# The attention stage of a fused kernel: six row transfers a unit instead of 24, steps taken off GpSimd, copies put on ScalarE, and a buffer of its own for the weighted sums

## The chip, the cores and the metric

The kernel runs on one core of a Trainium2 chip, as one program. A core has TensorE (PE, matrix products into PSUM), VectorE (DVE), ScalarE (ACT), GpSimd (POOL) and SyncE (SP, which here issues every DMA), each with its own queue; they meet only at semaphores. The metric is the device time of one execution in microseconds (us), lower is better; the median of several executions is compared. The element type is float32 at the boundary.

## The reference

Two layers run over x of shape (4, 512, 64, 64), seen as 4 images of 512 channels by 4096 columns. The first is a normalised Mamba block. The change touches only the second, with the image as the sequence axis of length 4 and the column as the batch:

```python
t = _to_tokens(x)                                   # (4, 4096, 512)
t = t + _L1_attn_ref(_ln_t(t), Wq, bq, Wk, bk, Wv, bv, Wo, bo, temperature)
t = t + _L1_ffn_ref(_ln_t(t), weight, bias)

# _L1_attn_ref: n = 4 images, 8 heads of 64 features
q = jax.nn.sigmoid(query @ Wq + bq); k = jax.nn.sigmoid(query @ Wk + bk); v = query @ Wv + bv
sink_incoming    = 1.0 / (_dot(q + EPS, k.sum(axis=2) + EPS) + EPS)
source_outgoing  = 1.0 / (_dot(k + EPS, q.sum(axis=2) + EPS) + EPS)
conserved_sink   = _dot(q + EPS, (k * source_outgoing[..., None]).sum(axis=2) + EPS) + EPS
conserved_source = clip(_dot(k + EPS, (q * sink_incoming[..., None]).sum(axis=2) + EPS) + EPS, -1, 1)
source_competition = softmax(conserved_source / temperature) * c
out = (q @ (k^T (v * source_competition))) * sink_incoming * sigmoid(conserved_sink)
return query + (out @ Wo + bo)

# _L1_ffn_ref
y = x @ (sign(W - mean(W)) * mean(|W|)) + bias
return _ste(y, round(clip(y, -1, 1) * 7) / 7)       # _ste(y, z) = y + (z - y)
```

With only 4 tokens, the kernel never forms the 64 by 64 matrices: it takes the 16 dots q(n).k(s) of every head, turns them into 16 weights, and adds up weighted v.

## The kernel before

**Layout.** A unit is 128 columns of all four images: a tile is 128 partitions x 4 channel groups x 512 (four images of 128). There are 32 units. `attention_stage` writes each engine's order out by hand: one `body(i, j, first, more, more2)` for every engine, called for i = 0..31, where the bodies 2 to 28 are a loop of three bodies at a time (three X buffers). Body i works on three units at once: it finishes the attention of unit i, makes q, k, v and the dots of unit i+1, normalises unit i+2, and runs the feed-forward layer of unit i-1.

**TensorE in a body**, in order: the q, k, v products `qkv(i, 0..11)` (12 of them, each 3 x 4 matmuls of 512 columns, since every operand is split into a high and a low part), and between them `chain(i, 0..4)` (small matmuls on `gs`, the rows of dots and sums, which give the weights), `mean_of` (means for the two normalisations), `ffn(i, 0..3)`, and `spread_w(i, c, part)`, which spreads the weights over partitions into two PSUM banks `wb`. Then `feature_sums`, and `outp(i, o)` with `dots(i + 1, ...)` in turn, four times.

**VectorE**: the elementwise part of the chain, `weigh` (wb times v, 16 products a unit, then half of a pairwise sum), `products` (q times k, 16 a unit, two buffers), `centre`, `scaleA`, the splits into high and low parts, the sigmoids' affine part (0.5 tanh + 0.5), `quantise` (3 passes) and `residual`. **ScalarE**: all evictions of q, k, v and y from PSUM, squares, Ln and Exp for the reciprocal deviation `rs`, tanh and exp of the chain, and the copies of `sums` and dots out of PSUM. **GpSimd**: `scaled` (xf times rs), `add_up` (second half of the pairwise sums, into `up`), `finish` (three passes of the straight-through step and the residual for each channel group) and `prepareA` (X += qn). **SyncE**: `load`, `rows_of_sums`, `store`, `rows_of_dots`.

**Shared memory.** qn and xf_hi lie at the same addresses, and so do xf and xf_lo; `up = xf`. So `add_up` of a unit may not write before the feed-forward matmuls have read xf_lo (lines 1907 on make GpSimd wait for them), and `centreA`, which writes qn, waits for the same.

**The rows.** `rows_of_dots` moves 16 blocks of 8 rows x 128 from `raw_dots` (which is a_half) into `gs`, each by a DMA of its own, and `rows_of_sums` moves 8 more. `chain(i+1, 0)` on TensorE waits for all 24 (`ROWS = PAIR + 2 * NB`).

In the rows of the profile, a_pr are the PSUM banks of the products, a_bc that of the chain, a_bg that of the dots, a_bs of the sums, a_wb of the spread weights, a_bl of the means; a_l is l2 or l1, a_prd the products or squares, a_t is t2.

## Time and profile before

| what | value |
|---|---|
| time, median of 3 runs | 11915.04 us (11900.67 to 11917.81) |
| the profiled execution | 11920.75 us, of it 11919.0 us span |
| granted TensorE clock, mean over the span | 0.905 |
| busy, share of the span | PE 79%, PEld 33%, DVE 83%, ACT 54%, POOL 72% |
| attention loop, window 8667 to 11674 us, granted clock | 0.89 |
| DMA in the attention stage, window 8800 to 11700 us | 21 GB/s mean |

The profiled execution lasted 1.71 us longer than its span, and 5.7 us longer than the median of the runs. The page cuts the span into 40 slices of 298 us: from slice 29 on (about 8400 us) GpSimd's digit falls from 8 to between 2 and 4 and the DMA's share to 0. That is where the Mamba stage ends and the attention stage begins; nothing before that border is touched by the change. Within the attention stage the timeline repeats body by body, so one body can be read row by row.

### The profile page before, as it was taken

What the parts mean: (1) busy time and instruction counts of PE and PEld (TensorE: products, weight loads), DVE (VectorE), ACT (ScalarE), POOL (GpSimd) and SP (SyncE); (2) the same over time, 40 slices, a digit from 0 to 9 for tenths busy, and PEclk for the clock granted to TensorE, in tenths of its full rate; (3) what the DMA queues carried; (4) which work ended last, traced back from release to release, by engine and by line L of the source; (5) the groups of instructions that cost most, each with busy time, mean ns of one, the idle gap of its engine ahead of it and who ended that gap; (6) DMA issues with size and microseconds to landing.
All of it is one profiled execution on the core that took longest, in us unless ns stands there. A gap on an engine that the chain in (4) does not pass through costs nothing. (4 is left out here: it accounts for less than half of the span.)

```text
span 11919.0 us, 126100 instructions
## 1 busy us (share of the span) xinstructions
PE 9461.0 (79%) x28836; PEld 3888.7 (33%) x28836; DVE 9850.7 (83%) x9198; ACT 6443.9 (54%) x10026; POOL 8539.5 (72%) x4310
## 2 busy tenths in 40 slices
PE   3888888888888888888888888887677878788876
PEld 1222222222222222222222222222444555445543
DVE  5989899999999989989898999897577776767675
ACT  3776667767677766767766677675222222222221
POOL 2898888888888988888888888887234443344334
PEclk8899999999999999999999999998898898888887
DMA  5333443343433344333334433333100000000000
GB/s 163 91 95 91 105 101 88 99 98 94 104 99 97 87 99 104 98 93 98 93 94 106 101 88 99 98 94 78 43 23 23 19 20 22 23 23 19 19 23 15
DMA packets 530006, 902.24 MB, mean 76 GB/s; under 512 B 70008, under 2 KB 208416, under 8 KB 527008
## 3 DMA queue, kind: packets, MB, share of 16 engines
q1 hardware_dynamic: 529184, 893.10, 29.5%
q8 instruction: 294, 4.82, 0.2%
q14 instruction: 528, 4.33, 0.1%
HBM read 545.76 MB, written 75.50 MB: 52 GB/s over the span
## 5 line engine op out<-in xcount | busy, mean ns | idle before, releaser
L956 POOL TENSOR_TENSOR hc<-h,cq 128x1024 f32<-128x1024 f32 x2048 | 4802.7, 2362 | 786.9 <-DVE h L814 624.6
L704 ACT ACTIVATE dA<-dt,A 128x512 f32<-128x512 f32 x4096 | 2781.9, 687 | 2335.6 <-DVE h L814 2294.3
L814 DVE TENSOR_TENSOR_SCAN h<-dA,state,dbx 128x512 f32<-128x512 f32 x3072 | 3732.5, 1266 | 277.4 <-ACT dA L704 274.6
L564 PE MATMUL yp<-hc,both 128*64 128x512 f32 x8192 | 2251.0, 645 | 966.4 <-POOL hc L956 965.6
L796 DVE TENSOR_TENSOR dbx<-u,bB 128x1024 f32<-128x1024 f32 x1536 | 1872.0, 1219 | 357.6 <-PE bB L554 215.1
L814 DVE TENSOR_TENSOR_SCAN h<-dA,state,dbp 128x512 f32<-128x512 f32 x1024 | 1255.6, 1268 | 91.6 <-POOL dbp L946 91.6
L946 POOL TENSOR_TENSOR dbp<-u,bq 128x1024 f32<-128x1024 f32 x512 | 1207.7, 2359 | 153.9 <-DVE h L814 95.6
L554 PE MATMUL bB<-dbc,sel 128*128 128x512 f32 x2048 | 1296.7, 718 | 3.3 <-DVE dbx L796 3.3
L564 PEld LDWEIGHTS yp<-hc,both 128*64 128x64 f32 x8192 | 451.7, 139 | 2543.6 <-POOL hc L956 1650.2
L1873 POOL TENSOR_TENSOR a_xf<-a_xf,a_rs 128x2048 f32<-128x2048 f32 x32 | 145.6, 4550 | 1249.9 <-ACT a_rs L1481 1249.9
L468 PE MATMUL bP<-xc,w_xp 128*128 128x512 f32 x512 | 368.1, 859 | 482.2 <-ACT xc L660 482.2
L1888 POOL TENSOR_TENSOR a_half<-a_l 128x256 f32<-128x256 f32 x256 | 187.0, 730 | 754.7 <-PE a_pr L1282 524.5
L554 PEld LDWEIGHTS bB<-dbc,sel 128*128 128x128 f32 x2048 | 334.9, 205 | 923.3 <-issue 733.5
L1741 DVE TENSOR_TENSOR a_l<-a_wb,a_v 128x512 f32<-128x512 f32 x512 | 329.2, 684 | 340.0 <-POOL a_half L1888 162.6
L1666 DVE TENSOR_TENSOR a_prd<-a_q,a_k 128x512 f32<-128x512 f32 x512 | 581.7, 1196 | 7.3 <-PE a_bg L1346 6.7
L1282 PE MATMUL a_pr<-a_xf,a_wo 128*128 128x512 f32 x1024 | 505.5, 639 | 6.2 <-POOL a_xf L1890 6.2
L704 ACT ACT_TABLE_LOAD x382 | 490.1, 1283 | 6.7
L468 PE MATMUL bP<-xn,w_tap 128*128 128x512 f32 x1024 | 468.4, 600 | 15.5 <-ACT xn L648 9.9
L468 PE MATMUL bQ<-xn,w_tap 128*128 128x512 f32 x1024 | 460.5, 592 | 1.0 <-ACT sq L642 1.0
L1519 ACT ACTIVATE a_half<-a_bg 128x512 f32<-128x512 f32 x32 | 19.2, 600 | 775.9 <-PE a_bg L1346 775.9
L1502 ACT ACTIVATE a_v<-a_pr,a_bv 128x512 f32<-128x512 f32 x128 | 88.1, 688 | 609.3 <-PE a_pr L1303 502.1
L710 ACT ACTIVATE state<-h 128x2 f32 (+1 forms) x2047 | 388.9, 190 | 0.0
(246 smaller groups left out, 15668.1 us busy)
## 6 DMA issues: line engine op xcount, KB each, us to landing
cq<-cd SPq DMA_DIRECT2D x1024, 256.0 KB, 4.0
bq<-cd SPq DMA_DIRECT2D x1024, 128.0 KB, 4.3
dt<-dt SPq DMA_DIRECT2D x512, 256.0 KB, 4.4
u<-u SPq DMA_DIRECT2D x512, 256.0 KB, 4.8
xs<-in_x_dram SPq DMA_DIRECT2D x16, 2048.0 KB, 7.8
xn<-in_x_dram SPq DMA_DIRECT2D x32, 1024.0 KB, 5.5
xr<-in_x_dram SPq DMA_DIRECT2D x32, 1024.0 KB, 5.4
x<-xr SPq DMA_DIRECT2D x32, 1024.0 KB, 5.7
```

The lines of the kernel that those rows point to most:

```text
L468: ins = mm(bank[:, :], w, v, start=(a == 0), stop=(a == last))
L554: mm(bB[kk % 2][:, :], k["sel"][:, kk, :], dbc[q][:, :], start=True, stop=True).then_inc(B_ready, 1)
L564: ins = mm(yp[m * HALF:(m + 1) * HALF, s % 2, :], k["both"][:, :], hc[s % HR][:, m, :], start=False, stop=(s >= NS - 2))
L704: A(dA[:, m, :], dt2[q][:, s % 2, m, :], ACT.Exp, scale=k["A"][:, s % 2 * NM + m, s // 2:s // 2 + 1]).then_inc(dA_ready, 1)
L710: A(kept[:, s % 2, :, s // 2:s // 2 + 1], h[s % HR][:, :, T - 1:T], ACT.Copy).then_inc(st_saved, 1)
L796: tt(dbx[b][:, :, :], u2[ch % 2][:, s % 2, :, :], bB[s // 2 % 2][:, :].unsqueeze(1).broadcast_to([P, NM, T]), ALU.mult).then_inc(dbx_ready, 1)
L814: nc.vector.tensor_tensor_scan(h[s % HR][:, m, :], dA[:, m, :], src[:, m, :], start, ALU.mult, ALU.add).then_inc(scan_done, 1)
L946: tt(dbp[:, :, :], u2[q][:, s % 2, :, :], bq[:, a, :].unsqueeze(1).broadcast_to([P, NM, T]), ALU.mult).then_inc(dbp_ready, 1)
L956: tt(hc[s % HR][:, :, :], h[s % HR][:, :, :], cq[part % 2][:, kk % CPAIRS, :].unsqueeze(1).broadcast_to([P, NM, T]), ALU.mult).then_inc(hc ...
L1282: ins = mm(bank, wt, mv, start=(a == 0), stop=(a == last))
L1666: ins = tt(prd[:, x % 2, a, :].rearrange("p (s t) -> p s t", s=NB), q[:, c, n * W:(n + 1) * W].unsqueeze(1).broadcast_to([P, NB, W]), kx[: ...
L1741: tt(l2[:, n % 2, :], wb[n % 2][:, :], v[:, c, :], ALU.mult).then_inc(wb_free, 1)
```

## The change

- **Rows.** `rows_of_sums` moves each strip by one DMA, `rows_of_dots` each image's 8 x 4 x 128 values by one, so a unit has 6 row DMAs, not 24 (`ROWS = NB + 2`). Row r of `gs` now means (n, h, s), not (n, s, h), and the masks follow.
- **GpSimd.** `scaled` is gone; VectorE has `scaleB` instead. `finish` has one pass for each channel group (y += t2), not three: the quantised value is stored as it is, without y + (z - y). `prepareA` runs as four instructions of one channel group.
- **ScalarE** gets the two sigmoids' affine part and the high parts of qn and xf (`high_partA`, `high_partB`); VectorE keeps the low parts (`low_partA`, `low_partB`).
- **Buffers.** `up` has a buffer of its own; `qd` is gone, and y is quantised in place. GpSimd's wait for the feed-forward matmuls is gone.
- **Order.** On TensorE every `spread_w` stands one place earlier. On VectorE `weigh(1)` stands ahead of `centreA` and `quantise`; `scaleB` ahead of `chain(3)`; `low_partB` behind `chain(4)`. On GpSimd `finish(0)` and `finish(1)` stand behind `add_up(2)`.

```diff
@@ rows_of_sums, rows_of_dots (SyncE)
                 for frm in (0, STRIP):
-                    for n in range(NB):
-                        sp.dma_start(gs[frm + n * HEADS:frm + (n + 1) * HEADS, 1, :],
-                                     sums[frm:frm + HEADS, n * W:(n + 1) * W]).then_inc(gs_ld, 16)
+                    sp.dma_start(gs[frm:frm + STRIP, 1, :],
+                                 sums[frm:frm + HEADS, :].rearrange("h (n t) -> h n t", n=NB)).then_inc(gs_ld, 16)
...
                 for n in range(NB):
-                    for s in range(NB):
-                        a = (n * NB + s) * HEADS
-                        sp.dma_start(gs[a:a + HEADS, 0, :],
-                                     raw_dots[n * STRIP:n * STRIP + HEADS, s * W:(s + 1) * W]).then_inc(gs_ld, 16)
+                    sp.dma_start(gs[n * STRIP:(n + 1) * STRIP, 0, :],
+                                 raw_dots[n * STRIP:n * STRIP + HEADS, :].rearrange("h (s t) -> h s t", s=NB)).then_inc(gs_ld, 16)
@@ body (TensorE)
-                if not first:
-                    for o in range(3):
-                        ffn(i, o)
                 spread_w(i, 0, 0)
                 if not first:
+                    ffn(i, 0)
+                    ffn(i, 1)
+                spread_w(i, 0, 1)
+                if not first:
+                    ffn(i, 2)
                     ffn(i, 3)
-                spread_w(i, 0, 1)
+                spread_w(i, 1, 0)
...
-                nxt(7, {2: (1, 0)})
-                nxt(8, {1: (1, 1), 3: (2, 0)})
-                nxt(9, {2: (2, 1)})
-                nxt(10, {1: (3, 0), 3: (3, 1)})
+                nxt(7, {2: (1, 1)})
+                nxt(8, {1: (2, 0), 3: (2, 1)})
+                nxt(9, {2: (3, 0)})
+                nxt(10, {1: (3, 1)})
@@ ScalarE
+            def sigmoid(dst, done):
+
+                A(dst[:, :, :], dst[:, :, :], ACT.Copy, scale=0.5, bias=0.5).then_inc(done, 1)
+
+            def high_partA(U):
+
+                if not (isinstance(U, int) and U == 0):
+                    for a in (QKV - 2, QKV - 1):
+                        b, no = at("q", U - 2, a)
+                        act.wait_ge(pr_ready[b], no + 1)
+                act.wait_ge(qn_ready, U + 1)
+                A(qn_hi[:, :, :], qn[:, :, :], ACT.Copy).then_inc(hi_ready, 1)
@@ VectorE
+            def scaleB(u):
+                dve.wait_ge(rsb, u + 1)
+                tt(xf[:, :, :], xf[:, :, :], rs[:, :].unsqueeze(1).broadcast_to([P, KT, T]), ALU.mult)\
+                    .then_inc(xf_ready, 1)
@@ GpSimd
-                tt(X[j][:, :, :], X[j][:, :, :], qn[:, :, :], ALU.add).then_inc(r1_ready, 1)
+                for c in range(KT):
+                    tt(X[j][:, c, :], X[j][:, c, :], qn[:, c, :], ALU.add).then_inc(r1_ready, 1)
...
-                step = 2 * KT * u + 2 * o
-                tt(qd[:, o, :], qd[:, o, :], y[:, o, :], ALU.subtract).then_inc(ste_step, 1)
-                pool.wait_ge(ste_step, step + 1)
-                tt(qd[:, o, :], y[:, o, :], qd[:, o, :], ALU.add).then_inc(ste_step, 1)
-                pool.wait_ge(ste_step, step + 2)
-                tt(qd[:, o, :], t2[:, o, :], qd[:, o, :], ALU.add).then_inc(res_ready, 1)
+                tt(y[:, o, :], t2[:, o, :], y[:, o, :], ALU.add).then_inc(res_ready, 1)
...
-                if not first:
-                    scaled(i - 1)
-                    for o in (2, 3):
-                        b, no = at("f", i, o)
-                        pool.wait_ge(pr_ready[b], no + 1)
```

VectorE in body 1, from the maximum of the chain to the weights ws, before:

```order
L1700 TENSOR_TENSOR a_mx<-a_z,a_mx 128x128
L1703 SCALAR_TENSOR_TENSOR a_csk<-a_al,a_rec 128x128
L1656 TENSOR_SCALAR a_q<-a_q 128x2048
L1707 SCALAR_TENSOR_TENSOR a_w<-a_gs,a_e 128x128
L1709 RECIPROCAL a_mx<-a_bc 128x128
L1711 TENSOR_TENSOR a_w<-a_csk,a_w 128x128
L1714 TENSOR_TENSOR a_z<-a_w,a_mx 128x128
L1718 TENSOR_SCALAR a_wp<-a_z 128x128
L1720 TENSOR_TENSOR a_w<-a_z,a_wp 128x128
L1722 TENSOR_SCALAR a_wp<-a_w 128x128
L1724 TENSOR_TENSOR a_wp<-a_w,a_wp 128x128
L1628 TENSOR_SCALAR a_xf_hi<-a_xf 128x2048
```

and the same place after:

```order
L1736 TENSOR_TENSOR a_mx<-a_z,a_mx 128x128
L1739 SCALAR_TENSOR_TENSOR a_csk<-a_al,a_rec 128x128
L1687 TENSOR_TENSOR a_xf<-a_xf,a_rs 128x2048
L1743 SCALAR_TENSOR_TENSOR a_w<-a_gs,a_e 128x128
L1745 RECIPROCAL a_mx<-a_bc 128x128
L1747 TENSOR_TENSOR a_w<-a_csk,a_w 128x128
L1750 TENSOR_TENSOR a_z<-a_w,a_mx 128x128
L1754 TENSOR_SCALAR a_wp<-a_z 128x128
L1756 TENSOR_TENSOR a_w<-a_z,a_wp 128x128
L1758 TENSOR_SCALAR a_wp<-a_w 128x128
L1760 TENSOR_TENSOR a_wp<-a_w,a_wp 128x128
L1764 TENSOR_SCALAR a_ws<-a_bc 96x512
```

The affine step on q has given its place to the scaling of xf, and the last row is already ws, because neither part of xf's split stands ahead of it any more.

VectorE in body 1, around the quantising, before (a_l<-a_wb,a_v is weigh):

```order
L1741 TENSOR_TENSOR a_l<-a_wb,a_v 128x512 x2
L1746 TENSOR_TENSOR a_half<-a_l 128x256
L1612 TENSOR_TENSOR a_qn<-a_X,a_bl 128x2048
L1763 TENSOR_SCALAR a_qd<-a_y 128x2048
L1765 TENSOR_SCALAR a_qd<-a_qd 128x2048
L1767 TENSOR_SCALAR a_qd<-a_qd 128x2048
L1741 TENSOR_TENSOR a_l<-a_wb,a_v 128x512 x2
L1746 TENSOR_TENSOR a_half<-a_l 128x256
L1741 TENSOR_TENSOR a_l<-a_wb,a_v 128x512 x2
L1746 TENSOR_TENSOR a_half<-a_l 128x256
L1656 TENSOR_SCALAR a_k<-a_k 128x2048
```

and after:

```order
L1777 TENSOR_TENSOR a_l<-a_wb,a_v 128x512 x2
L1782 TENSOR_TENSOR a_half<-a_l 128x256
L1777 TENSOR_TENSOR a_l<-a_wb,a_v 128x512 x2
L1782 TENSOR_TENSOR a_half<-a_l 128x256
L1656 TENSOR_TENSOR a_qn<-a_X,a_bl 128x2048
L1798 TENSOR_SCALAR a_y<-a_y 128x2048
L1800 TENSOR_SCALAR a_y<-a_y 128x2048
L1802 TENSOR_SCALAR a_y<-a_y 128x2048
L1777 TENSOR_TENSOR a_l<-a_wb,a_v 128x512 x2
L1782 TENSOR_TENSOR a_half<-a_l 128x256
```

Eight of the 16 weighings now stand ahead of the centring and the three quantising passes (before it was four), and the affine step on k has left the engine.

## Rows read from the trace of the kernel before

**Rows 1.** The page's 40 slices: GpSimd's busy tenths.

```profile
POOL 2898888888888988888888888887234443344334
```

**Rows 2.** Windows view of the loop; timeline of ScalarE, the dots' copy, 28 bodies apart.

```profile
8667.00:11674.00 3007.00, 2413.46 (x10416) 1503.82 (x10416) 2123.07 (x2352) 678.25 (x840) 1226.50 (x1064) 0.89 0.08 21
...
8667.25 0.60 ACT L1519 ACTIVATE a_half<-a_bg 128x512 f32<-128x512 f32 x1 [25.59 <-PE a_bg L1346]
...
11674.74 0.60 ACT L1519 ACTIVATE a_half<-a_bg 128x512 f32<-128x512 f32 x1 [25.25 <-PE a_bg L1346]
```

**Rows 3.** Timeline (start, length in us) of a body's start; last, from the waits.

```profile
10172.39 0.60 ACT L1519 ACTIVATE a_half<-a_bg 128x512 f32<-128x512 f32 x1 [25.59 <-PE a_bg L1346]
10173.02 10.70 SPq L1242 DMA_DIRECT2D a_gs<-a_half  x16
...
10177.85 1.09 PE L1303 MATMUL a_pr<-a_qn_lo,a_wq_hi 128*128 128x512 f32 x4
...
10184.84 3.79 PE L1282 MATMUL a_bc<-a_gs,a_masks 128*128 128x128 f32 x16 [5.91 <-DMA a_gs<-a_half]
...
PE a_bc L1282 <- DMA a_gs<-a_half: 112.3, 19, 6.0
```

**Rows 4.** Timeline: the same matmuls one body later, behind the loop's branch.

```profile
10292.28 1.95 PE L1282 MATMUL a_bc<-a_gs,a_masks 128*128 128x128 f32 x16
```

**Rows 5.** Timeline of the chain's maximum and exponent; last, the same in body 31.

```profile
10198.48 4.55 POOL L1873 TENSOR_TENSOR a_xf<-a_xf,a_rs 128x2048 f32<-128x2048 f32 x1 [40.38 <-ACT a_rs L1481]
10198.94 4.24 DVE L1700 TENSOR_TENSOR a_mx<-a_z,a_mx 128x128 f32<-128x128 f32 x1
...
10203.21 0.31 ACT L1537 ACTIVATE a_e<-a_mx 128x128 f32<-128x128 f32 x1 [4.23 <-DVE a_mx L1700]
...
10207.37 0.84 PE L1282 MATMUL a_bc<-a_wp,a_gather 128*96 128x128 bf16 x12 [0.45 <-DVE a_wp L1724]
...
11794.11 0.29 DVE L1700 TENSOR_TENSOR a_mx<-a_z,a_mx 128x128 f32<-128x128 f32 x1
```

**Rows 6.** Timeline from the third quantising pass to the feature sums.

```profile
10226.56 1.23 DVE L1767 TENSOR_SCALAR a_qd<-a_qd 128x2048 f32<-128x2048 f32 x1
...
10228.44 0.40 PE L1386 MATMUL a_wb<-a_ws,a_spread 96*128 96x128 bf16 x4 [3.78 <-DVE a_l L1741]
...
10246.60 0.62 PE L1334 MATMUL a_bs<-a_q,a_put 128*32 128x512 f32 x1
```

**Rows 7.** Timeline of the body's end; last, the chain view's piece for the dots.

```profile
10255.52 2.49 DVE L1634 TENSOR_TENSOR a_qn<-a_qn,a_rs 128x2048 f32<-128x2048 f32 x1
10257.93 1.75 DVE L1666 TENSOR_TENSOR a_prd<-a_q,a_k 128x512 f32<-128x512 f32 x1
...
10260.76 4.94 POOL L1878 TENSOR_TENSOR a_X<-a_X,a_qn 128x2048 f32<-128x2048 f32 x1
10261.27 4.98 DVE L1666 TENSOR_TENSOR a_prd<-a_q,a_k 128x512 f32<-128x512 f32 x1
...
10270.89 2.49 DVE L1666 TENSOR_TENSOR a_prd<-a_q,a_k 128x512 f32<-128x512 f32 x4
...
10278.12 1.00 PE a_bg L1346 x8
```

**Rows 8.** Groups, 8800 to 11700 us: busy us, mean ns | idle before, releasers.

```profile
L1628 DVE TENSOR_SCALAR a_xf_hi<-a_xf 128x2048 fp32r<-128x2048 f32 x27 | 33.0, 1221 | 0.0
L1630 DVE TENSOR_TENSOR a_xf_lo<-a_xf,a_xf_hi 128x2048 fp32r<-128x2048 f32 x27 | 61.9, 2292 | 0.9
...
L1470 ACT ACTIVATE a_prd<-a_qn 128x2048 f32<-128x2048 f32 x27 | 51.2, 1897 | 0.1
...
L1888 POOL TENSOR_TENSOR a_half<-a_l 128x256 f32<-128x256 f32 x216 | 157.8, 731 | 615.0 <-PE a_pr L1282 458.4 <-DVE a_l L1741 156.6
```

**Rows 9.** Timeline of the end: the first of GpSimd's last 12 passes; the store.

```profile
11897.87 1.26 POOL L1896 TENSOR_TENSOR a_qd<-a_qd,a_y 128x512 f32<-128x512 f32 x1 [18.73 <-DVE a_qd L1767]
...
11913.54 2.31 SPq L1249 DMA_DIRECT2D out_dram<-a_qd  x4
```

More of the change, by code:

```diff
@@ L1541, in body @@
                         ffn(i, o)
+                if more:
+                    q_half(i, 0)
+                    sigmoid(q, q_ready)
                 nxt(7)
@@ L1567, in _ @@
                 qkv(-1, a)
+            for a0, dst, done in ((0, q, q_ready), (KT, kx, k_ready)):
+                q_half(-1, a0)
+                sigmoid(dst, done)
             squareA(1)
             rstdA(1)
+            high_partA(1)
             take_sums(0)
@@ L1778, in body @@
                 chain(i, 2)
-                if more:
-                    sigmoid(i, 0, q, q_ready)
+                if not first:
+                    scaleB(i - 1)
                 chain(i, 3)
+                chain(i, 4)
                 if not first:
-                    splitB(i - 1)
-                chain(i, 4)
+                    low_partB(i - 1)
                 if more2:
@@ L1789, in body @@
                 weigh(i, 0)
+                weigh(i, 1)
                 if more2:
@@ L1793, in body @@
                     quantise(i)
-                weigh(i, 1)
-                if more:
-                    sigmoid(i, KT, kx, k_ready)
                 weigh(i, 2)
```

107 lines of the change are left out of this document (54 added, 53 removed).

## The prediction, made before the result was known

> **What bounds the kernel now.** The slices come first: GpSimd's digits fall to between 2 and 4 where the attention stage begins [rows 1], and the change touches nothing to the left of that. Then the timeline of ScalarE: the copy of the dots comes once in a body, and 28 bodies take 11674.74 - 8667.25 = 3007.5 us, so 107.4 us each [rows 2]. In that stretch PE is busy 2413 of 3007 us, DVE 2123, ACT 678, POOL 1227. No engine is full: the body is a ring of hand-overs, and what counts is who waits for whom at each. So I follow one body on the timeline, the one from 10172.39 (dots copied) to 10279.12 (dots of the next done, 10278.12 + 1.00) [rows 3, 7], and take the others to be like it. Four places in it can move.
>
> **Place 1, the rows of the dots.** The copy ends at 10172.99, SyncE issues 16 DMAs in 10.70 us (0.67 each), and TensorE, which had finished its second q product at 10178.94, stands still for 5.91 us until the rows are there at 10184.84 [rows 3]. This happens in 19 of 27 bodies, 112.3 us in all. In the others, behind the loop's branch, the first chain matmuls start at 10292.28, 13.2 us after the dots, held by TensorE itself. They take 1.95 us there and 3.79 us after the idle stretch [rows 3, 4]: the lower clock level after idling costs 1.84 us more. With four DMAs the last is issued at 10173.02 + 4 x 0.67 = 10175.7. The last of the 16 was on its way for 10184.84 - 10183.72 = 1.1 us at least; for a DMA of 32 rows I bound the trip by 1.1 and four times that, 4.4, so the rows land between 10176.8 and 10180.1. Nearest to the row is 1.1, since the 128 rows are the same as before. TensorE is then not held, and the matmuls end at 10178.94 + 1.95 = 10180.9, not 10188.6: 7.7 us, in 19 of 27 bodies, **5.4 us a body**; with 4.4 it is 4.6.
>
> **Place 2, the chain.** GpSimd's scaling of xf runs for 4.55 us from 10198.48, and VectorE's 128x128 maximum beside it takes 4.24 us; where GpSimd does not run, in body 31, the same takes 0.29 [rows 5]. The exponent, and with it chain 3 on TensorE, waits for that. After the change the maximum ends at 10199.2, the exponent at 10199.6, and chain 3 runs behind the product that TensorE has in hand, from 10200.7 to 10201.2. But the scaling stands on VectorE ahead of chain 3's elementwise part: 2.4 us, the length of the same operation for qn [rows 7], from 10199.8 to 10202.2. The part behind it took 2.8 us (10204.44 to 10207.22), so chain 4 starts at 10205.1, not 10207.37 [rows 5]: 2.3 us, with a new wait of about 1 us on TensorE (its next product ends at 10204.0). Then come one product (2.85), ffn (4 x 1.87), the mean and three spreads where there were two (0.46 more): the eighth product starts at about 10218.6 instead of 10219.85. The low part of xf is done at 10209.0 (2.29 [rows 8]), just as the first ffn may start; the high part, now on ScalarE, 1.90 us like the square of the same size [rows 8], runs from 10202.2 and is hidden under chain 3's part.
>
> **Place 3, weighing and quantising.** GpSimd's adds wait 458.4 us in 27 bodies, 17 us in each, for the ffn matmuls, because up lies on xf [rows 8]. That wait goes. It was mostly beside TensorE's ffn, and what comes late next is VectorE: behind 10218.6 the second half of weigh(1) waits for its spread inside the eighth product (ends 10221.0), 1.75 us; centring 2.29; quantising 3 x 1.25, to 10228.8; one weighing, and TensorE gets its next bank free at 10229.5. Before, it stood still until 10228.44 [rows 6]. So the stall stays, about 4 us long, but fewer steps are left behind it: a spread (1.1), two products with a spread (3.3 and 0.9), the wait for weigh(3), 4.7 for the rest. That wait depends on how far GpSimd's two finish passes (1.26 to 1.28 each [rows 9]) hold up VectorE's sum of squares (1.9): the feature sums start between 10241.8 and 10243.1, not 10246.60 [rows 6]. That is 3.5 to 4.8 us, places 2 and 3 together, and I take **4.1**. ScalarE's two sigmoid copies (1.90 each) are here: k's stands ahead of the eviction of the ninth product, done at 10229.6, and TensorE needs that bank at 10233.9, so 4.3 us of cover.
>
> **Place 4, the products beside GpSimd.** Four q-times-k products that nobody disturbs take 2.49 us, 0.62 each; beside GpSimd's 128x512 passes one takes 1.75, and beside prepareA (4.94 us) one takes 4.98 [rows 7]. The four behind scaleA took from 10258.01 to 10266.86, 8.85 us. After the change the finish passes are over by then, and prepareA starts as soon as qn is scaled, in four pieces, so each product meets one piece: 4 x 1.75 = 7.0 us, **1.85 us** less. The bounds are 2.5 (no meeting) and 8.85. That ScalarE makes qn's high part takes 1.2 us from VectorE behind it (xf's takes 1.22 [rows 8]), which is worth nothing: the third output product covers it. The rest, 12.25 us to 10279.1, stays.
>
> A rule to weigh here. A product beside GpSimd takes 1.75 us [rows 7]. The Trainium skill (SBUF — State Buffer, Who interferes with whom) says that the port pair shared by VectorE and GpSimd is held for a whole instruction and the other engine is fully blocked. By that a product would cost 0.68 + 1.28 = 1.96 us, four 7.8, and the sum would save 0.8 us a body less, 24 us in all. The row says 1.75, and I go by it.
>
> **The sum.** A body saves 5.4 + 4.1 + 1.85 = 11.4 us. Bodies 1 to 30: 342. Body 0 has no ffn and no scaling, only place 1 and a little of place 4: 8. Body 31: its chain waited longer for the rows (7.4 us off), its weighing was held by GpSimd's passes, about 10 us: 17. The end: GpSimd's 12 passes from 11897.87 until the store at 11913.54, 15.7 us, become 4, 5.3 us [rows 9]; scaling on VectorE is 2.2 shorter, and the high part on ScalarE 0.7 longer: 12. Before body 0, the two moved sigmoids and splits nearly cancel: 0. In all 379: 11920.75 - 379 = 11542 us for an execution like the profiled one, which lay 5.7 us above the median of the runs; for the median **11536 us**. With the bounds (place 1: 2 to 5.4, places 2 and 3: 2.5 to 5.5, place 4: 0 to 4) a body saves 5 to 15 us.
>
> **The rivals.**
> - **VectorE takes the place back.** It has one large step more in the chain (2.4), and if weighing, centring and quantising in their new order leave TensorE waiting as long as before, places 2 to 4 give nothing: 30 x 5.4 + 37 = 199, 11716 us. For it speaks that the 4 us stall stays; against it, that 3.9 us of a single maximum and four passes of 1.2 us leave VectorE. Chance 0.13.
> - **More than I count.** The idle stretches shrink, so the lower clock level goes too (1.84 us at one place [rows 3, 4]), and products meet GpSimd less: 15 us a body, 30 x 15 + 37 = 487, 11428 us. Chance 0.16.
> - **ScalarE becomes the queue.** Four copies of 1.90 us stand ahead of evictions. If all were exposed, 7.6 us a body: 11.4 - 7.6 = 3.8, so 151 in all, 11764 us. Against it: the covers above, and ACT is busy 678 of 3007 us. Chance 0.06.
> - **Slower: the four row DMAs go one after another.** One DMA reads 8 partitions. A DMA of 8 rows takes 0.67 to issue and 1.1 on its way, 1.77 [rows 3]; if one of 32 rows took four times that, 7.1, and the next only began then, the rows would land 28.4 us after SyncE's start, at 10201.4, 16.6 us later than now, and 15.8 later behind the loop's branch: 16.3 on the mean, less 6 from places 2 to 4: 10.3 x 30 = 309 slower, less 37: 12187 us. It decides from about 4.5 us a DMA on. Against it: 16 DMAs of the same kind landed within 1.1 us of the last issue's end, so they overlap. Chance 0.03.
> - **My forecast**, 11536, with its own range of 11450 to 11640. Chance 0.62.
>
> **How the numbers follow.** Range 11430 to 11690: it holds the forecast's case with its bounds and most of the one above; outside are VectorE's, ScalarE's and the slow DMAs' cases, 0.2 together. Faster by over 0.2% (24 us, about what a measurement of this kernel can tell from none): 0.95; the same 0.02; slower 0.03.
>
> **What would show it.** A body of 96 us. Place 1: no wait of chain 0 for the DMA, and its 16 matmuls in 1.95. Place 2: the maximum at 0.29 and chain 4 waiting for VectorE about 1 us. Place 3: a wait of spread_w for a weighing of about 4 us left, GpSimd's adds no longer waiting for a_pr. Place 4: four products in 7 us and no single one near 5. I am wrong if chain 0 still waits for the rows, if ScalarE's evictions of v come late, or if the wait in place 3 is much over 4 us.

## The result, and the profile after

The changed kernel takes 11400.01 us (median of 4 runs, 11398.33 to 11409.0) against 11916.42 us before (4 runs, 11900.67 to 11920.19): a ratio of 0.9571, with a 95% interval from 0.9554 to 0.9587. It is faster by 516 us where 379 were forecast; 11400 lies 136 us under the forecast and 30 us below the range. The rival "more than I count" (15 us a body, 11428 us) is the one that came nearest.

First the same view as [rows 2]: the copy of the dots 28 bodies apart, and the stretch between.

```profile
8640.07 0.60 ACT L1545 ACTIVATE a_half<-a_bg 128x512 f32<-128x512 f32 x1 [15.70 <-PE a_bg L1344]
...
11210.54 0.60 ACT L1545 ACTIVATE a_half<-a_bg 128x512 f32<-128x512 f32 x1 [15.66 <-PE a_bg L1344]
```

The windows view of it (length; then busy us and count for PE, weight loads, DVE, ACT, POOL; granted clock, DMA share, GB/s):

```profile
8640.00:11210.00 2570.00, 2293.20 (x10416) 1427.78 (x10416) 1848.17 (x2268) 888.16 (x952) 781.04 (x896) 0.94 0.09 25
```

A body takes (11210.54 - 8640.07) / 28 = 91.8 us, not 107.4 and not the 96 forecast. The two rows say more than their lengths. Both hold the same 10416 matmuls, but PE was busy 2413.46 us in them before and 2293.20 us now: 86.2 against 81.9 us a body. So of the 15.6 us saved, 11.3 are idle time of TensorE (21.2 down to 9.9) and **4.3 are matmuls that run faster**, with the mean granted clock up from 0.89 to 0.94. My sum of 11.4 us was a sum of waits, with about 1.2 us of clock in it (1.84 us in two bodies of three).

The start of a body, as [rows 3] showed it (timeline: start, length, engine; "SPq" is SyncE issuing):

```profile
9925.65 0.60 ACT L1545 ACTIVATE a_half<-a_bg 128x512 f32<-128x512 f32 x1 [17.21 <-PE a_bg L1344]
9926.28 2.89 SPq L1240 DMA_DIRECT2D a_gs<-a_half  x4
...
9931.11 1.09 PE L1301 MATMUL a_pr<-a_qn_lo,a_wq_hi 128*128 128x512 f32 x4
9932.04 1.95 PE L1280 MATMUL a_bc<-a_gs,a_masks 128*128 128x128 f32 x16
```

Four transfers are issued in 2.89 us, chain 0 starts behind TensorE's own product without a wait, and its 16 matmuls take 1.95 us as behind the branch before [rows 4].

What TensorE waits for now (waits view, 8800 to 11200 us, 26 bodies: us in total, times, longest):

```profile
PE a_wb L1384 <- DVE a_l L1777: 101.8, 35, 3.9
PE a_bg L1344 <- DVE a_prd L1702: 84.2, 54, 2.3
PE a_pr L1301 <- issue: 35.2, 16, 2.7
PE a_bc L1280 <- DVE a_wp L1760: 22.9, 26, 1.0
PE a_bl L1287 <- DVE a_l L1633: 18.3, 26, 0.7
```

The wait for the DMA [rows 3] and the one for the exponent [rows 5] are gone from it. Left are the weighing stall (3.8 us once a body), the products, the loop's branch ("issue"), about 0.9 us for the weights at chain 4, and 0.7 us for a mean. Around the weighing stall, and then at the four products that [rows 7] showed:

```profile
9139.62 1.09 PE L1301 MATMUL a_pr<-a_qn_lo,a_wv_hi 128*128 128x512 f32 x4
9144.53 1.21 PE L1384 MATMUL a_wb<-a_ws,a_spread 96*128 96x128 bf16 x8 [3.82 <-DVE a_l L1777]
9145.50 2.05 PE L1301 MATMUL a_pr<-a_qn_hi,a_wv_hi 128*128 128x512 f32 x4
9147.35 1.91 PE L1301 MATMUL a_pr<-a_qn_hi,a_wv_lo 128*128 128x512 f32 x4
...
9997.96 5.71 DVE L1702 TENSOR_TENSOR a_prd<-a_q,a_k 128x512 f32<-128x512 f32 x4
...
9998.12 6.67 POOL L1906 TENSOR_TENSOR a_X<-a_X,a_qn 128x512 f32<-128x512 f32 x4 [9.31 <-DVE a_qn L1678]
```

Behind the 3.82 us of standing still, spreads take 1.21 instead of 0.62 and products 2.05 and 1.91 instead of 1.18 and 1.09: that is TensorE at the lower of its two levels (1.2 of 2.4 GHz; the granted clock reads 0.50 from 9144.5 to 9149.5 us). The products take 5.71 us, not 7.0: VectorE has started the first 0.16 us before GpSimd's first piece, so it is not held up, and only the other three meet a piece.

The end of the program, as in [rows 9], is 4.92 us of four adds and then the store:

```profile
11396.85 4.92 POOL L1923 TENSOR_TENSOR a_y<-a_t,a_y 128x512 f32<-128x512 f32 x4 [48.82 <-DVE a_y L1802]
```

### The profile page after: what moved, and what is told of

It is laid out like the page before. It is cut to its first block and busy times, and to the rows that moved or that the text cites. A ratio compares the mean times of both kernels' runs of the same rounds, so it can differ in the third digit from the quotient of the medians.

```text
span 11407.3 us, 125234 instructions
## 1 busy us (share of the span) xinstructions
PE 9321.1 (82%) x28836; PEld 3801.1 (33%) x28836; DVE 9541.7 (84%) x9102; ACT 6683.6 (59%) x10154; POOL 8037.8 (70%) x4118
## 5 line engine op out<-in xcount | busy, mean ns | idle before, releaser
L1280 PE MATMUL a_pr<-a_up,a_wo 128*128 128x512 f32 x1024 | 507.8, 642 | 4.9 <-POOL a_up L1918 4.9
L1702 DVE TENSOR_TENSOR a_prd<-a_q,a_k 128x512 f32<-128x512 f32 x512 | 498.9, 1034 | 7.9 <-PE a_bg L1344 7.9
L1906 POOL TENSOR_TENSOR a_X<-a_X,a_qn 128x512 f32<-128x512 f32 x128 | 215.7, 1713 | 391.4 <-DVE a_qn L1678 391.4
L559 PE MATMUL yp<-xc,ddiag 128*128 128x512 f32 x512 | 328.3, 777 | 35.6 <-DVE yg L826 35.0
L468 PEld LDWEIGHTS bP<-xc,w_xp 128*128 128x128 f32 x512 | 113.3, 245 | 679.1 <-ACT xc L659 512.5
```

Source lines behind the costliest of these rows:

```text
L468: ins = mm(bank[:, :], w, v, start=(a == 0), stop=(a == last))
L1280: ins = mm(bank, wt, mv, start=(a == 0), stop=(a == last))
L1702: ins = tt(prd[:, x % 2, a, :].rearrange("p (s t) -> p s t", s=NB), q[:, c, n * W:(n + 1) * W].unsqueeze(1).broadcast_to([P, NB, W]), kx[: ...
```

## The experiments

The questions were: which edit carries the gain, and which of my terms hid the 136 us. Theory A: the shortfall is TensorE's clock level behind long waits, which I had counted once. Rivals: contention with GpSimd was under-priced, or a wait that I had called covered was not. In each comparison the kernel before was timed too (11909 to 11913 us); "against the change" below is against 11400 us. The 95% interval of a median of four runs reaches some 18 us to either side, so a difference of under 20 us is not told from none. In the diffs, "..." stands for hunks that are left out.

**u_rows24.** The changed kernel with the 24 row DMAs.

```diff
-                    sp.dma_start(gs[n * STRIP:(n + 1) * STRIP, 0, :],
-                                 raw_dots[n * STRIP:n * STRIP + HEADS, :].rearrange("h (s t) -> h s t", s=NB)).then_inc(gs_ld, 16)
+                    for s in range(NB):
+                        a = (n * NB + s) * HEADS
+                        sp.dma_start(gs[a:a + HEADS, 0, :],
+                                     raw_dots[n * STRIP:n * STRIP + HEADS, s * W:(s + 1) * W]).then_inc(gs_ld, 16)
... (the sums' strips and the masks go back likewise)
```

> The changed kernel with its rows moved by 24 transfers again (and the order of rows in the masks that goes with them). My first place, as forecast: 5.4 us of each of 30 bodies and some 7.5 more in the last one, so 11400 + 170 = 11570 us, and TensorE's first chain waits for a DMA again, 6 to 7 us later after the copy of the dots than now (6.4 us). Rival, the rows only hid behind other late work and something else is now due just before: under +60 us (below 11460).

Measured: 11583.48 us (ratio 0.9726, 0.971 to 0.9742), 183 us against the change. Its waits have the DMA's row again:

```profile
PE a_bc L1283 <- DMA a_gs<-a_half: 104.7, 21, 5.9
```

Place 1 holds, in its size too.

**b_rows6.** The kernel before with only the six row DMAs: the same edit the other way round.

> The kernel before with only its rows moved by 6 transfers instead of 24 (and the order of rows in the masks). By my place 1 this is 5.4 us in a body, 7.5 at the end: 11910 - 170 = 11740 us. On the changed kernel the same part is worth 183 us. Theory A: the parts add up, 11715 to 11750. Theory B: in the kernel before GpSimd's scaling and weighted sums are late anyway, so that an earlier chain waits for them: less than 110 us gained, over 11800. Theory C: more than 200 us gained, under 11710, since the late chain also cost something further on.

Measured: 11714.78 us (0.9832, 0.9815 to 0.9848), 197 us less than before (11911.55). Bodies that do not follow the branch fall from about 107 to 99 us (8 us, forecast 7.7), those behind it stay at 106 to 108 (forecast: no gain). The time lies 0.2 us under the lower end of Theory A (the part adds up) and outside Theory C; all else in the change is then worth 11715 - 11400 = 315 us, where my sum had about 200.

**u_scale_pool.** The scaling of xf back on GpSimd.

```diff
 # DVE body
-                if not first:
-                    scaleB(i - 1)
                 chain(i, 3)
 # POOL body
+                if not first:
+                    scaled(i - 1)
                 add_up(i, 0)
... (scaled itself, and the last unit)
```

> The changed kernel with only the scaling of xf back on GpSimd, at the head of a body, and off VectorE. Theory A (the part of my forecast's shortfall at place 2 is TensorE's clock level behind a long wait for e): GpSimd's 4.5 us pass lies across VectorE's steps to e, e comes 1.5 to 3 us later, and in the bodies behind the loop's branch the next products run at 1.9 us instead of 1.1 us: +60 to +110 us, 11460 to 11510. Theory B (the steps on record were right, place 2 is worth 1.25 us in a body, half of it by this edit): +10 to +30 us. Theory C: VectorE is freed of a 2.3 us pass, so no loss or a gain: at or below 11400.

Measured: 11483.14 us (0.9643, 0.9627 to 0.9659), 83 us against the change: theory A. GpSimd's pass takes 4.57 us, the maximum of 128x128 beside it takes 3.54 us and not 0.29 (4.25 behind the branch), and the exponent comes late. In the bodies that do not follow the branch (the loop's first aside) TensorE then waits 2.3 us and stays at full clock (first two rows; 91.8 us a body on the mean against 90.1). In the eight behind the branch it waits 3.0 us, and in seven of them it falls (the other rows; 99.8 us against 96.1):

```profile
9123.14 0.46 PE L1280 MATMUL a_bc<-a_e,a_masks 128*128 128x128 f32 x2 [2.33 <-ACT a_e L1563]
9123.36 1.18 PE L1301 MATMUL a_pr<-a_qn_hi,a_wk_hi 128*128 128x512 f32 x4
...
9222.25 0.77 PE L1280 MATMUL a_bc<-a_e,a_masks 128*128 128x128 f32 x2 [3.04 <-ACT a_e L1563]
9222.67 2.05 PE L1301 MATMUL a_pr<-a_qn_hi,a_wk_hi 128*128 128x512 f32 x4
9224.52 1.91 PE L1301 MATMUL a_pr<-a_qn_hi,a_wk_lo 128*128 128x512 f32 x4
9226.23 1.91 PE L1301 MATMUL a_pr<-a_qn_lo,a_wk_hi 128*128 128x512 f32 x4
```

**d_late_e.** The changed kernel with the exponent made late by VectorE alone (a pass over constants into a buffer that is empty then).

```diff
+                    M4 = masks[:, 0:4, :].rearrange("p a b -> p (a b)").unsqueeze(1).broadcast_to([P, KT, T])
+                    tt(up[:, :, :], M4, M4, ALU.add)
                     tt(mx[:, :], z[:, :], bc[:, 0:W], ALU.max).then_inc(c_step, 1)
```

> The changed kernel with one more pass of VectorE over 2048 columns (2.28 us; it writes a buffer that is empty at that time, from constants, and meets nothing of GpSimd's) ahead of the maximum of the scores, so that e comes later by 2.3 us and nothing else changes. Theory A (a wait of TensorE for e that is long enough takes its clock to the lower level in the bodies behind the loop's branch): +1.5 to 2.3 us in two bodies of three and +4 to +4.5 us in the third, where the next four products show 1.9 us instead of 1.1 us; +80 to +90 us. Theory B (no such step of the clock; the price is the wait): +2 us in each body, +45 to +65 us, and the same price in all bodies.

Measured: 11458.02 us (0.962, 0.9604 to 0.9636), 58 us against the change. Theory B's number. The 2.28 us came out as two waits, 1.3 to 1.7 us for the exponent and 1.5 for the weights (0.6 more than before), and behind neither did the clock fall (the product after each took 1.18 and 1.17). I had expected one long wait. So this run does not contradict the fall behind 3.04 us, but it gives no support either: it shows a plain delay of the chain costing 1.9 us a body, the same behind the branch (2.0) as elsewhere (1.9).

```profile
9215.03 0.46 PE L1280 MATMUL a_bc<-a_e,a_masks 128*128 128x128 f32 x2 [1.28 <-ACT a_e L1563]
9215.25 1.18 PE L1301 MATMUL a_pr<-a_qn_hi,a_wk_hi 128*128 128x512 f32 x4
```

**u_prep_one.** GpSimd's sum of X and qn in one instruction.

```diff
-                for c in range(KT):
-                    tt(X[j][:, c, :], X[j][:, c, :], qn[:, c, :], ALU.add).then_inc(r1_ready, 1)
+                tt(X[j][:, :, :], X[j][:, :, :], qn[:, :, :], ALU.add).then_inc(r1_ready, KT)
```

> The changed kernel with GpSimd's sum of X and qn in one instruction of 2048 columns, not in four of 512. Theory A (pieces help twice: each meets one product, and the first product is through before the first piece starts): the four products of the place go from 5.7 us back to about 8.9, +3.2 us in a body, +95 us, 11495. Theory B, the sum on record (7.0 against 8.85 us): +1.85 us in a body, +55 us, 11455. Theory C, the work as such and not its cut decides: within 15 us of 11400.

Measured: 11407.97 us (0.9585, 0.9569 to 0.9601), 8 us against the change, less than the runs can tell from nothing: theory C, against me and against the step on record. The rows say why.

```profile
9159.25 6.80 DVE L1702 TENSOR_TENSOR a_prd<-a_q,a_k 128x512 f32<-128x512 f32 x4
...
9159.48 4.82 POOL L1905 TENSOR_TENSOR a_X<-a_X,a_qn 128x2048 f32<-128x2048 f32 x1 [8.24 <-DVE a_qn L1678]
```

One product stands through the whole pass (6.80 - 3 x 0.62 = 4.9 us), the other three are free; with pieces three are 1.67 us apart from one to the next, where undisturbed ones are 0.62 apart. That is 6.80 against 5.71 us, and the low part behind it, which meets the fourth piece in the changed kernel (2.69 us), takes 2.27 here. Over both, the cut is worth 9.07 - 8.40 = 0.7 us of VectorE's time: most of the blocked time is only shared out differently. The 8.85 us of [rows 7] had a final pass of GpSimd in them as well, and I had put its disappearance down to the cut.

**u_order.** The old order of weighing, rounding, spreads and feed-forward groups.

```diff
 # DVE body (TensorE's spreads and ffn groups go back to their old places too)
                 weigh(i, 0)
-                weigh(i, 1)
                 if more2:
                     centreA(i + 2, j2)
                 if not first:
                     quantise(i)
+                weigh(i, 1)
```

> The changed kernel with the old order: VectorE clamps and rounds between the first and the second weighing, and TensorE spreads the weights and runs the feed-forward groups in the places of before. By the step on record the new order is worth 2.85 us in a body: +85 us, 11485. Rival: TensorE stands for VectorE once in a body either way (3.8 us now), the order only moves the stall: within 20 us of 11400.

Measured: 11408.15 us (0.9582, 0.9566 to 0.9598), 8 us against the change, again less than the runs can tell from nothing: the rival. The wait for weighings is the same to half a us over 2400 us:

```profile
PE a_wb L1384 <- DVE a_l L1775: 102.3, 92, 3.1
```

What I called "fewer steps are left behind it" is worth nothing that shows. But this run shows the clock best. Its bodies that do not follow the branch take anything from 87.7 to 92.2 us, and the same wait of 2.97 us stands in both kinds: of 19 such waits, 11 are followed by products at the lower level and 8 by products at the full one. First a slow one (about 92 us), then a fast one (87.8):

```profile
9599.27 1.21 PE L1384 MATMUL a_wb<-a_ws,a_spread 96*128 96x128 bf16 x8 [2.97 <-DVE a_l L1775]
9600.23 2.06 PE L1301 MATMUL a_pr<-a_qn_hi,a_wv_lo 128*128 128x512 f32 x4
9602.09 1.91 PE L1301 MATMUL a_pr<-a_qn_lo,a_wv_hi 128*128 128x512 f32 x4
...
9691.45 0.40 PE L1384 MATMUL a_wb<-a_ws,a_spread 96*128 96x128 bf16 x4 [2.97 <-DVE a_l L1775]
9692.05 0.40 PE L1384 MATMUL a_wb<-a_ws,a_spread 96*128 96x128 bf16 x4 [0.20 <-DVE a_l L1775]
9692.25 1.17 PE L1301 MATMUL a_pr<-a_qn_hi,a_wv_lo 128*128 128x512 f32 x4
9693.26 1.09 PE L1301 MATMUL a_pr<-a_qn_lo,a_wv_hi 128*128 128x512 f32 x4
```

The same instructions behind the same wait take 2.06 and 1.91 us in one body, 1.17 and 1.09 in the next. In the fast body the granted clock reads 1.00 from 9651 to 9720 us, and 0.98 in its last 19 us; in the slow one it reads 0.57 from 9599 to 9606 us.

**u_copies.** The two sigmoids and two high parts back on VectorE.

```diff
 # DVE body (and the same for k behind quantise, and the high parts ahead of each low part)
                 chain(i, 3)
+                if more:
+                    sigmoid(i, 0, q, q_ready)
                 chain(i, 4)
```

> The changed kernel with the two sigmoids and the two high parts back on VectorE: the first sigmoid behind the steps to the row sums, the second behind the rounding, each high part ahead of its low part. Four passes of about 1.2 us more on VectorE and 1.9 us less each on ScalarE in a body. So far the parts undone one by one have given back 183 (rows), 83 (scaling), 8 (pieces) and 8 us (order) of the 516. Theory A: what is left, some 230 us, is mostly VectorE's relief from these copies, since TensorE waits for VectorE in three of the four places: +100 to +230 us, 11500 to 11630. Theory B: VectorE is busy 72% of the time and takes them in its idle time: under +40 us.

Measured: 11481.03 us (0.964, 0.9624 to 0.9656), 81 us against the change, between the two theories. The stall for the weighing grows and the feed-forward groups wait for the low part of xf:

```profile
PE a_wb L1384 <- DVE a_l L1752: 125.4, 29, 5.0
...
PE a_pr L1280 <- DVE a_xf_lo L1660: 25.8, 25, 1.0
```

VectorE is busy 72% of the time with the copies off it, but it has no idle time where it matters: k's sigmoid (1.2 us) sits in the weighing stall.

**u_finish3.** Three passes of GpSimd for each output group again.

```diff
+                tt(y[:, o, :], t2[:, o, :], y[:, o, :], ALU.add).then_inc(ste_step, 1)
+                pool.wait_ge(ste_step, step + 1)
+                tt(y[:, o, :], y[:, o, :], t2[:, o, :], ALU.subtract).then_inc(ste_step, 1)
+                pool.wait_ge(ste_step, step + 2)
                 tt(y[:, o, :], t2[:, o, :], y[:, o, :], ALU.add).then_inc(res_ready, 1)
```

> The changed kernel with three passes of GpSimd for each of the four output groups in a body, as the straight-through steps had, written so that the values stay the same up to rounding (t2 is added, taken away and added again). Eight passes of 0.6 to 0.8 us more on GpSimd in a body, half of them beside the last weighing, half ahead of the sum of X and qn, which meets the products. Theory A: they cost what they meet, 1 to 2.5 us in a body, +30 to +75 us. Theory B: GpSimd has 30% load and VectorE's slack covers it: within 15 us of 11400. With theory C they delay the last weighted sums and so the first output product: over +100 us.

Measured: 11493.9 us (0.9647, 0.9631 to 0.9663), 94 us against the change, near the bound of C and over A. VectorE stands 5.8 us in each last weighing for GpSimd's half:

```profile
DVE a_l L1777 <- POOL a_half L1916: 146.2, 25, 5.9
```

Most of that eats VectorE's idle time ahead of the first residual (203.1 us for 26 bodies in the changed kernel, 48.3 here). The 94 us hold some 17 for body 31 and the end (8 passes of 1.2 us more among them) and 2.5 us a body: TensorE's idle time 1.3, its busy time 1.2.

**u_up_xf.** The weighted sums in xf's memory, with GpSimd's wait for the feed-forward groups.

```diff
-        up = sb("a_up", [P, KT, T])
+        up = xf
... (a buffer for the weights' loading takes its old place)
 # POOL body
+                    for o in (2, 3):
+                        b, no = at("f", i, o)
+                        pool.wait_ge(pr_ready[b], no + 1)
                 add_up(i, 0)
```

> The changed kernel with the weighted sums in xf's memory again, so that GpSimd's first add of a body waits for the last two feed-forward groups. The parts undone one by one so far give 183 + 83 + 81 + 94 + 8 + 8 = 457 of the 516 us. Theory A: this is the rest, some 60 us, 11460, with VectorE waiting for GpSimd's half in the first weighing. Theory B: the wait lies beside TensorE's feed-forward groups and VectorE's first sums, as the prediction had it: within 15 us of 11400, and the rest of 516 is what the parts give only together.

Measured: 11466.94 us (0.9631, 0.9614 to 0.9647), 67 us against the change: theory A. The wait is not covered. VectorE's third product of the first weighing needs the memory that GpSimd's add has not read yet, and through it TensorE's spreads wait 148.7 us in place of 101.8:

```profile
DVE a_l L1778 <- POOL a_half L1917: 150.2, 50, 5.4
...
PE a_wb L1385 <- DVE a_l L1778: 148.7, 89, 3.9
```

In 10 of the 28 bodies the clock falls behind this wait of only 1.7 to 1.8 us (granted 0.51 from 10077.2 to 10079.6 us, 1.00 before it):

```profile
10075.85 0.40 PE L1385 MATMUL a_wb<-a_ws,a_spread 96*128 96x128 bf16 x4 [1.73 <-DVE a_l L1778]
...
10077.19 2.65 PE L1302 MATMUL a_pr<-a_qn_hi,a_wk_hi 128*128 128x512 f32 x4
```

The seven parts undone one by one give 183 + 83 + 81 + 94 + 67 + 8 + 8 (the last two: cut and order) = 524 us, against 516 for all at once. Seven differences, each good to some 18 us, cannot show this to 8 us; but no large part of the gain is missing or counted twice, so no large part owed its gain to another.

**v1.** From here on, what is left. GpSimd's sum of X and qn held until the unit's products are done.

```diff
                 if more2:
+                    pool.wait_ge(prd_ready, HALVES * (i + 2))
                     prepareA(i + 2, (j + 2) % XS)
```

> The changed kernel with GpSimd's sum of X and qn held until the unit's eight products are done. If the meeting of products and pieces is what TensorE waits for behind the first output products (84 us in 26 bodies), some 3 us in a body go: -90 us, 11310. Undoing the cut of that pass cost only 8 us, which speaks for less: the pieces then meet VectorE's sums at the head of the next body, ahead of the first chain, and within 20 us of 11400 is the rival.

Measured: 11302.23 us (0.9486, 0.947 to 0.9502), 98 us less than the change. The four products take 2.49 us and the row "a_bg waits for a_prd" is gone from TensorE's waits; the wait for a mean grows, from 18.3 us to 41.6. Cutting the meeting up was worth 8 us, which is within the noise, moving it away 98.

**v2.** The rounding, and with it the final adds, moved out of the weighing.

```diff
 # DVE body
                 if more2:
                     centreA(i + 2, j2)
-                if not first:
-                    quantise(i)
                 weigh(i, 2)
...
                 weigh(i, 3)
+                if not first:
+                    quantise(i)
                 if more:
                     products(i + 1, 0)
 # POOL body
                 add_up(i, 2)
+                add_up(i, 3)
                 if not first:
                     finish(i - 1, 0)
                     finish(i - 1, 1)
-                add_up(i, 3)
-                if not first:
                     finish(i - 1, 2)
```

> The changed kernel with VectorE's clamping and rounding moved from behind the second weighing to behind the fourth (ahead of the first products), and all four of GpSimd's final adds behind its last weighted sums. TensorE's wait of 3.8 us for a weighing (101.8 us in 26 bodies) is followed by two products at 1.9 us instead of 1.1 and spreads at 1.1 to 1.2 instead of 0.6, another 2.5 to 3 us. Theory A (stall and clock level go together): -3.6 to -6 us in a body, 11220 to 11290. Theory B (only the wait): -2 to -3 us, 11310 to 11340. Theory C (the passes just come late at the products, where VectorE sits idle for 5.5 us ahead of the residual, and the wait moves there): within 30 us of 11400.

Measured: 11261.29 us (0.9457, 0.9441 to 0.9473), 139 us less than the change: theory A. TensorE's wait for weighings falls from 101.8 us to 38.9, none over 0.8, and the products inside the weighing run at 1.18 and 1.09 us. Of the 4.5 us a body, 2.5 are idle time and 2.0 the clock.

```profile
PE a_wb L1384 <- DVE a_l L1777: 38.9, 112, 0.8
```

**v12.** Both moves.

> Both moves of the two kernels ahead at once. If they are worth something alone, they add: with A of both, 11130 to 11200; with the final adds and the sum of X and qn now both behind the last weighted sums, the second move makes the first worth more (GpSimd's queue there grows by two passes): 11150 to 11250 is my estimate.

The two edits of v1 and v2 together.

Measured: 11152.06 us (0.9366, 0.935 to 0.9381), 248 us less than the change (98 + 139 = 237): the two add, and the estimate of 11150 to 11250 holds at its lower end.

**b_straight, u_straight, v12_straight.** The 27 looped bodies written out, in the kernel before, the changed one and v12.

```diff
-            with eng.Fori(1, NU // XS) as a:
-                body(3 * a - 1, 2, False, True, True)
-                body(3 * a, 0, False, True, True)
-                body(3 * a + 1, 1, False, True, True)
+            for i in range(2, NU - 3):
+                body(i, i % XS, False, True, True)
```

> The kernel before with its 27 looped bodies written out, no loop. In it the body behind the branch is only 1.1 us longer than the others, since SyncE's 24 transfers are under way during the branch. Theory A (hidden there): 9 x 1 to 2 us, 11890 to 11905. Theory B (the lower clock level behind the branch and the e wait is the branch's doing, 2.5 us each time): 11870 to 11890. Rival: fetching straight code costs every engine: slower than 11930.

> The changed kernel with its 27 looped bodies written out. The body behind the branch is 5.4 to 5.8 us longer (95.8 against 90.5 and 90.1): 9 x 5.5 = 50 us, 11350. If only TensorE's own 2.7 us gap counts, 11376. Rival: straight code costs fetches, 11400 or slower.

> The kernel with both moves, its 27 looped bodies written out: 5.3 us in each body behind the branch (87.7 against 82.4): 11152 - 48 = 11104 us, if the saving is independent of the moves. Rival: no gain or a loss by fetching, 11150 or more.

Measured: 11885.68 us (0.9979, 0.9969 to 0.9988), 28 us less than before; 11322.39 (0.9503, 0.9487 to 0.9519), 78 less than the change; 11068.92 (0.929, 0.9275 to 0.9306), 83 less than v12. Forecast had been 11350 for the second and 11104 for the third. In the kernel before, the branch hid largely behind the 24 transfers: chain 0 started 12.9 us after the dots' copy behind the branch and 12.4 elsewhere. The change uncovered it: 12.7 against 6.4 us. Both straight kernels gained more than I had expected, since the bodies that do not follow the branch got faster too (88.7 us each in the changed kernel, against 90.1 and 90.5). The 28 us of the first lie where its Theory B had them (the clock behind the branch): in the table below its TensorE is busy 1.6 us less a body and idle 0.6 us more, and no product behind the wait for the exponent is slow. That wait is also shorter there, 2.3 to 2.7 us and not 3.0, so this is not a test of the branch alone. In the changed kernel a body behind the branch shows this on TensorE:

```profile
9741.40 0.50 PE L1301 MATMUL a_pr<-a_qn_hi,a_wq_hi 128*128 128x512 f32 x1 [2.23 <-issue]
9744.02 1.32 PE L1301 MATMUL a_pr<-a_qn_hi,a_wq_hi 128*128 128x512 f32 x3 [2.12 <-issue]
9745.14 1.91 PE L1301 MATMUL a_pr<-a_qn_hi,a_wq_lo 128*128 128x512 f32 x4
```

All kernels from one view, the windows of the same 28 bodies (10416 matmuls, a few more or fewer where the cut falls in a body), each divided by 28:

| kernel | body, us | TensorE busy | TensorE idle | granted clock |
|---|---|---|---|---|
| before | 107.4 | 86.2 | 21.2 | 0.89 |
| b_straight | 106.4 | 84.6 | 21.8 | 0.90 |
| b_rows6 | 101.6 | 84.1 | 17.4 | 0.92 |
| changed | 91.8 | 81.9 | 9.9 | 0.94 |
| u_rows24 | 97.1 | 83.1 | 14.0 | 0.93 |
| u_scale_pool | 94.1 | 82.4 | 11.7 | 0.94 |
| d_late_e | 93.8 | 81.8 | 11.9 | 0.95 |
| u_prep_one | 92.2 | 81.3 | 10.9 | 0.94 |
| u_order | 92.0 | 81.9 | 10.1 | 0.95 |
| u_copies | 94.4 | 81.9 | 12.5 | 0.95 |
| u_finish3 | 94.3 | 83.1 | 11.2 | 0.94 |
| u_up_xf | 94.1 | 82.3 | 11.8 | 0.95 |
| u_straight | 88.8 | 80.3 | 8.5 | 0.96 |
| v1 | 88.4 | 80.9 | 7.4 | 0.96 |
| v2 | 87.3 | 79.9 | 7.4 | 0.97 |
| v12 | 83.9 | 79.0 | 4.9 | 0.99 |
| v12_straight | 80.7 | 78.1 | 2.6 | 1.00 |

The row of the last one:

```profile
8621.00:10879.00 2258.00, 2186.16 (x10420) 1363.61 (x10416) 1773.93 (x2269) 889.97 (x952) 797.32 (x897) 1.00 0.10 28
```

TensorE is now busy 2186 of 2258 us: this stage has found its bound, and the same matmuls that took 86.2 us a body before take 78.1.

## Why the prediction was right in direction and short in size

One body, cut at the places of the prediction, as means over the same 28 bodies of both traces (us):

| stretch | before | after | saved | forecast |
|---|---|---|---|---|
| dots' copy to the end of chain 0 (place 1) | 15.8 | 10.1 | 5.7 | 5.4 |
| to the eighth product (place 2) | 31.9 | 28.9 | 3.0 | 1.25 |
| to the feature sums (place 3) | 27.3 | 23.4 | 3.9 | 2.85 |
| to the next copy (place 4) | 32.4 | 29.4 | 3.0 | 1.85 |
| body | 107.4 | 91.8 | 15.6 | 11.4 |

**The step that failed** is the term for TensorE's clock. I had priced the lower level at one place, 1.84 us at the first chain in two bodies of three, which is 1.2 us a body; the matmuls got faster by 4.3 us a body. The mechanism was right and its direction too; this term of the sum was too small, and it accounts for (4.3 - 1.2) x 30 = 93 of the 136 us. The idle time that went was 11.3 us where I had 11.4 - 1.2 = 10.2, another 33 us; contention and waits that I had called covered share those, and how is not separated. Of the clock's 4.3 us the table of all kernels above puts 1.2 with the rows (u_rows24), 1.2 with the final passes (u_finish3), 0.5 with the scaling and 0.4 with the memory of the sums, 3.3 together; so the place that I had priced was priced rightly, and the others I had left out. That was my rival "the lower clock level goes too", to which I gave 0.16: I had seen the level once [rows 3, 4], priced it once, and left the others to a rival instead of counting them. The mean granted clock of 0.89 in [rows 2] was a sign that it stood in more places. The range was too narrow by my own bounds as well: 15 us a body gives 11428 us, and I began the range at 11430.

**Place 1, right.** 7.8 us in bodies that do not follow the branch (forecast 7.7) and 0.3 behind it (forecast none). On the whole kernel the part is worth 183 to 197 us, forecast some 175.

**Place 2, the mechanism right, the term too small.** The maximum is back at 0.29 us and TensorE waits about 0.9 us at chain 4, as foretold. The body that I followed went from 31.25 us (10219.85 - 10188.6) to 28.9, so it gave 2.35 us where I had 1.25: chain 4 starts 16.0 us behind the end of chain 0, where I had 16.5, and the eighth product 13.0 behind chain 4, where I had 13.5. The other 0.7 us are the sentence "and take the others to be like it". In the body that I followed TensorE kept its clock behind the wait for the exponent; in the next one, behind the branch, it did not, at the same wait:

```profile
10203.66 0.46 PE L1282 MATMUL a_bc<-a_e,a_masks 128*128 128x128 f32 x2 [3.02 <-ACT a_e L1537]
10203.88 1.18 PE L1303 MATMUL a_pr<-a_qn_hi,a_wk_hi 128*128 128x512 f32 x4
...
10309.27 0.77 PE L1282 MATMUL a_bc<-a_e,a_masks 128*128 128x128 f32 x2 [3.04 <-ACT a_e L1537]
10309.69 2.05 PE L1303 MATMUL a_pr<-a_qn_hi,a_wk_hi 128*128 128x512 f32 x4
```

So it went in all eight bodies behind the branch, and with the six transfers alone (b_rows6) in 14 of 27 bodies. u_scale_pool brings it back: 2.05, 1.91 and 1.91 us for three sets of four matmuls that take 1.18, 1.09 and 1.09.

**Place 3, too small, and for a wrong reason.** The traces give 3.9 us, forecast 2.85. I drew it from the order ("fewer steps are left behind it"), and u_order prices the order at 8 us in all. What was worth something instead are two things that I had priced at or near nothing: GpSimd's wait for the feed-forward groups, "mostly beside TensorE's ffn" (u_up_xf: 67 us), and the copies with their "4.3 us of cover" on ScalarE, where the question was not whether ScalarE could hide them but what VectorE did with the time (u_copies: 81 us). But no part undone alone gives this stretch back. In the new order a third spread stands ahead of the eighth product, and u_up_xf loses its 2.4 us there, in place 2; u_copies loses 1.2 us in place 2, 0.7 in place 3 and 0.5 in place 4. The parts add up over a body, and not place by place, so which of them made the 3.9 us stays open.

**Place 4, too small and put down to the wrong edit.** I had 1.85 us for the cut into pieces. The stretch gave 3.0, and the cut itself gave 0.3 (8 us, u_prep_one), if anything. The final passes gave the rest: "the finish passes are over by then" stood in my text as a remark, not as a term. u_finish3 prices them at 94 us with the end, and 2.5 us a body of it stand in this stretch (31.9 us against 29.4); body 31 and the end cost another 17 us in u_finish3.

**The rule that was weighed.** With one whole pass of GpSimd a product stands for all of it (4.9 us beside 4.82), and products that meet a piece each are 1.67 us apart. Undisturbed, products are 0.62 us apart and pieces 1.23 (v1: 4.94 for four), 1.85 together; my 0.68 + 1.28 was a product's own length and the length of a final pass. The Trainium skill (SBUF — State Buffer, Who interferes with whom) has the engine that issues second wait until the other's instruction is finished: the trace agrees for the long pass, and for the short ones it shows a little less. Neither number decided anything: what mattered was how many us of GpSimd's work lie beside VectorE's where TensorE waits for VectorE.

**The sum.** The bodies gave (15.6 - 11.4) x 30 = 126 of the missing 136 us. The rest lies outside them: the work ahead of body 0 ended 3 us earlier, where I had 0, body 31 and the end gave 33 us, where I had 29, body 0 gave 6, where I had 8, and some 5 us are the distance of the two profiled executions from the medians.

**The others.** VectorE taking the place back, ScalarE's queue and the slow DMAs did not happen: the four DMAs are issued in 2.89 us and chain 0 does not wait. Body 31, the one with the long waits left, still waits 2.06 us for the rows, where I had its DMA wait gone, and its first output product starts 61.7 us ahead of the span's end, 77.4 before. From there on 15.7 us are saved, where I had 12 for the end; body 31 up to there gave what I had, 17 us.

## What to carry to other kernels

Where an engine that sets the time stands still often, count its busy time as well as its waits: at the lower clock level the same matmuls take 1.9 us and not 1.1, and a wait that goes can take the slow matmuls behind it with it. Take bodies of every kind (here the one behind the loop's branch) before one is called the pattern. Price each removed step by the engine that waits behind it, and treat work of GpSimd beside VectorE as VectorE's own time: cutting it up changed little here, moving it away from the products was worth 98 us, and moving VectorE's own long passes out of a place that TensorE waits for another 139.

## What the runs showed of the hardware

- The same wait can leave TensorE at full clock in one body and at half in the next, so that bodies of 88 and 92 us stand beside each other with nothing changed in the program. Waits of 1.3 to 1.6 us for the exponent and of 1.5 for the weights did not lower it (d_late_e, 28 of each). A wait of 1.7 to 1.8 did in 10 bodies of 28 (u_up_xf), one of 2.3 in one of 20 (u_scale_pool), one of 2.97 in 11 of 19 (u_order), one of 3.0 in seven of the eight bodies behind the branch (u_scale_pool); one of 3.8 or more did in every body of the changed kernel. So the clock does not go by the length of the wait alone; what decides is open.
- The parts of this change add up to 524 us against 516, though they meet on the same engines. The branch is the exception: 28 us in the kernel before, 78 in the changed one.
- The loop's branch costs TensorE two gaps of 2.2 and 2.1 us in the body shown and the clock behind them; 27 bodies of straight code ran with no loss to fetching that could be seen.
- I had not expected that a pass of 128x512 on GpSimd would hold a product up for less than the pass takes alone (1.67 - 0.62 = 1.05 against 1.23 us). One reading is that VectorE gets in between instructions; it was not tested.
